# Third edge stage: the five additions of a batch at other places among VectorE's operations

### What is the reference?

```python
q, k, v = (qkv[:, 0], qkv[:, 1], qkv[:, 2])
score = jnp.einsum('ehd,ehd->eh', q[dst], k[src]) * SCALE
mx = jax.ops.segment_max(score, dst, num_segments=n)
ex = jnp.exp(score - mx[dst])
denom = jax.ops.segment_sum(ex, dst, num_segments=n)
attn = ex / denom[dst]
msg = attn[:, :, None] * v[src]
h_new = jax.ops.segment_sum(msg, dst, num_segments=n)
```

### Which lines change?

Only the tuple's value for the third stage differs:

```diff
-            DONE = (2, 3, 3, 4, 4) if dots else (0, 1, 2, 3, 4)
+            DONE = (0, 1, 1, 4, 5) if dots else (0, 1, 2, 3, 4)
```

### What did one profiled run look like?

One profiled execution on the slowest core, in us unless ns is written; L12 is line 12 of the kernel. 1 busy time (PEld: TensorE's weight loads), 2 busy tenths in 40 slices (PEclk: granted clock), 3 DMA queues, 4 the chain that ended last, 5 costly groups with the idle time before them and its releaser, 6 DMA issues. The chain is left out here.

```text
span 3496.2 us, 56508 instructions
## 1 busy us (share of the span) xinstructions
PE 2608.9 (75%) x12404; PEld 2110.9 (60%) x12405; DVE 2097.1 (60%) x4839; ACT 1229.9 (35%) x2826; POOL 1675.5 (48%) x1709
## 2 busy tenths in 40 slices
PE   4687888875887888637992558888888726599993
PEld 3566666654666666437992336666666515599993
DVE  4677777764777677564225648888888775511113
ACT  3333333333333333211330035666656312133331
POOL 0677777705777777102551037777777200022220
PEclk9677777786777677757996778888888866699997
DMA  4566666515666665043775157787877202355555
GB/s 95 157 161 153 160 156 159 144 32 143 156 157 155 156 155 148 25 157 114 212 210 120 56 163 232 229 232 225 233 221 229 85 5 108 119 182 183 182 181 145
DMA packets 211581, 536.17 MB, mean 153 GB/s; under 512 B 61729, under 2 KB 102028, under 8 KB 203331
## 3 DMA queue, kind: packets, MB, share of 16 engines
q0 software_dynamic: 96192, 284.94, 31.5%
q1 hardware_dynamic: 112643, 248.77, 22.9%
q10 hardware_dynamic: 2688, 1.82, 0.2%
HBM read 495.45 MB, written 39.94 MB: 153 GB/s over the span
## 5 line engine op out<-in xcount | busy, mean ns | idle before, releaser
L761 POOL DMA_INDIRECT e_rowbuf<-row_tab,e_idx x1440 | 1432.7, 995 | 822.8 <-DMA e_gates<-gate_tab 368.1
L128 PE MATMUL e_p_z<-e_rowbuf,e_hot 125*126 125x264 f32 (+2 forms) x2880 | 929.2, 479 | 23.7 <-DVE e_rowbuf L1027 17.1
L128 PEld LDWEIGHTS e_p_z<-e_rowbuf,e_hot 125*126 125x126 f32 x2880 | 648.5, 236 | 178.1 <-issue 40.3
L128 PE MATMUL e_p_q<-z,e_codet 125*125 x960 | 319.5, 496 | 75.9 <-issue 58.2
L833 ACT ACTIVATE e_zb<-e_p_z 30x264 f32<-30x264 f32 (+1 forms) x480 | 174.7, 379 | 517.7 <-PE e_p_z L128 514.4
L1561 ACT ACTIVATE x_ht<-x_p_h,x_pack 128x128 f32<-128x128 f32 x704 | 201.2, 368 | 439.2 <-PE x_p_h L128 439.2
L128 PEld LDWEIGHTS x_p_h<-x_xt,x_pack 128*128 128x128 f32 x2816 | 337.6, 194 | 6.0
L128 PE MATMUL x_p_h<-x_xt,x_pack 128*128 128x128 f32 x2816 | 338.0, 277 | 0.0
L128 PE MATMUL x_p_y<-x_w,x_ht 128*128 x1408 | 323.4, 379 | 0.0
L128 PEld LDWEIGHTS e_p_q<-z,e_codet 125*125 125x125 f32 x960 | 229.5, 249 | 138.1 <-issue 89.3
L1482 POOL DMA_INDIRECT y_tab<-x_yb,x_home x120 | 119.4, 995 | 395.8 <-DVE x_yb L1589 392.5
(11 more groups left out here) (294 smaller groups left out, 3026.7 us busy)
## 6 DMA issues: line engine op xcount, KB each, us to landing
e_codet<-code_tab SPq DMA_DIRECT2D x144, 610.4 KB
x_pack<-in_pack SPq DMA_DIRECT2D x56, 1030.0 KB, 5.2
x_pack<-in_pack SPq DMA_DIRECT2D x64, 516.0 KB, 3.6
e_rowbuf<-row_tab,e_idx POOLq DMA_INDIRECT x1440
x_got<-y_tab SPq DMA_DIRECT2D x20, 560.0 KB
x_w<-in_w SPq DMA_DIRECT2D x16, 512.0 KB, 9.5
x_w<-in_w SPq DMA_DIRECT2D x8, 1024.0 KB, 12.8
row_tab<-kv SPq DMA_DIRECT2D x26, 250.0 KB
```

The costliest lines, as they stand in the source:

```text
L128: return nc.tensor.matmul(*args, **kw)
L761: g.indirect_dma_start(out=rowbuf[k][:, q, 0:ATT[l]["ROW"]], out_offset=None, in_=row_tab[l], in_offset=bass.IndirectOffsetOnAxis(ap=idx[k ...
```

### How long did it take before?

| | |
|---|---|
| median of 3 runs | 3501.13 us (3500.22 to 3503.43) |
| profiled execution, its own time | 3497.91 us |
| span of the profiled execution | 3496.2 us |
| VectorE busy over the span | 2097.1 us (60%) |
| TensorE matmul busy over the span | 2608.9 us (75%) |
| GpSimd busy over the span | 1675.5 us (48%) |
| third edge stage, first and last addition | 2093.1 to 2771.9 us |

### Faster or slower?

The edit hardly moved the run time (-0.43%).

The changed kernel took 3485.86 us (median of 6 runs, 3484.85 to 3489.77) against 3502.01 us of the kernel before (6 runs, 3500.22 to 3506.02). The ratio is 0.9957, 95% interval 0.9945 to 0.9969: 16.2 us faster, where 28 us were forecast. The two profiled executions show a little less: spans of 3496.2 and 3488.0 us. A single execution of this kernel can lie some microseconds off its median, so sizes are taken from the timed runs, and the traces say where in a batch the time is.

The account below looks back on a forecast made before the run. VectorE's chain in the third edge stage was taken as the bound, GpSimd's gathers as a near second limit. Saving 0.70 us less 0.05 gives 0.65 us, times 47 batches 31 us, cut to 28: 3473 us, range 3458 to 3488.

Parts of the forecast that it names:

- VectorE, busy 87 of 100 us, has the longest chain and sets the batch: Third edge stage, 48 batches of about 14.2 us: VectorE runs the longest chain, busy 87.09 of 100 us, TensorE 83.83.
- An addition taken out of the chain saves 0.35 us, two of them 0.70 us: Additions behind the fourth reduction and behind the weighting leave VectorE's chain, saving 0.35 us each, 0.70 us a batch.
- The one taken from between the last reduction and the first scan counts nothing, as TensorE turns the scores meanwhile: Second addition taken from between the score sums: nothing counted, since TensorE's turning of the scores runs beside it.
- The two further additions behind the scan need 1.1 us, the wait there is 1.3 us in the mean, so they are nearly free: Three additions behind the second scan instead of one: 1.1 us inside the 1.3 us wait before L1016, free on average.
- The exponential's wait takes an addition for nothing: Before L1027, an addition costing 0.35 us fills a 0.34 us wait; 0.05 us charged together with those behind the second scan.
- GpSimd's gathers, 13.6 us for ten, are a second limit near by, worth 3 us of the forecast: Ten gathers need 13.6 us against 13.55 asked; part of the gain may become row waits, so 28 us taken, not 31.
- The way to slower, the additions delaying the subtraction by 0.5 us and GpSimd's limit taking the savings,: Three additions overrun the wait before L1016, delaying subtraction, weighting and gathers; GpSimd's limit takes the savings: 3510 us; slower 0.04.

### Why the prediction had the direction right and the gain too large

**The main cause.** The kernel became 16.2 us faster, where 28 us were forecast. The gain is what VectorE's chain lost at two places, 0.65 us a batch, less what it paid behind the second scan. The additions are made in fixed program order ahead of L1016, which reads the turned maxima, and with three of them at least 2.09 us pass from the second scan's start to L1016, whatever TensorE has ready. Before, with one addition, 24 of 46 batches needed less than 2.1 us. In the changed kernel VectorE reaches L1016 with the maxima already there, without any idle time, in 23 of 46; in such batches the additions, and not TensorE, set when the subtraction, the exponential and the weighting start. With two of the three left out the kernel took 3471.4 us instead of 3485.9; with one of them put back behind the last reduction it took 3475.4 us.

**VectorE, busy 87 of 100 us, has the longest chain and sets the batch: right.** The operations and their number are the same before and after, and the time follows the length of VectorE's chain: the changed kernel and the four tried beside it, one of which leaves out two additions, are all faster, by 4 to 30 us.

**An addition taken out of the chain saves 0.35 us, two of them 0.70 us: nearly right.** The stretch of the weighting fell by 0.31 us and that of the score sums by 0.35 us. The weighting's fell by 0.35 us in most batches; in 11 of 46 VectorE idles ahead of the next multiplications, 1.1 us each before and 1.2 us after, so part of the saving went into that wait. Moving this addition alone brought 14.5 us.

**The one taken from between the last reduction and the first scan counts nothing, as TensorE turns the scores meanwhile: nearly right in size, with another reason.** The median from the last reduction to the first scan fell by 0.13 us only (1.60 to 1.46). The rest went into a wait of VectorE for its own reduction, as this batch of the changed kernel shows:

```profile
2409.71 1.27 DVE L986 TENSOR_REDUCE e_sc<-e_prod 125x16 f32<-125x512 f32 x2
2411.39 0.44 DVE L956 TENSOR_TENSOR acc2x<-acc2x,e_zb 126x272 f32 x1 [0.41 <-DVE e_sc L986]
2411.75 0.66 DVE L1007 TENSOR_TENSOR_SCAN e_fw<-e_gates,e_p_turn 40x250 f32<-40x250 f32 x1
```

The first row holds the last two reductions. Before L1007 no idle time is noted, so the turned scores were there already. The mean did not fall at all, because TensorE was late in some batches (below).

**The two further additions behind the scan need 1.1 us, the wait there is 1.3 us in the mean, so they are nearly free: this is the step that failed.** The forecast named the overrun in batches with a short wait, but charged only 0.05 us for it and the exponential's wait together, by a mean set against a mean. The wait varied from batch to batch: before, the maxima came 2.2 to 3.2 us after the scores' turning where the granted clock was 1.00, and up to 4.2 us after it where the clock fell. Where the wait is longer than the additions, the surplus gives nothing back for the batches where it is shorter. Between TensorE's turning of the maxima (L907) and L1016 stood 0.29 us more than before, and leaving the two additions out gave back 14.5 us, 0.31 us a batch. The list of waits gave the longest, 2.5 us, beside the mean of 1.3, which was reason enough to look at single batches.

**A smaller term that the sum did not have: TensorE comes late.** TensorE's turning of the scores (L900) started more than 1.0 us behind the start of the last reduction in 11 of 46 batches of the changed kernel, in 5 before; that is 0.13 us in the mean. The windows and the timeline of the changed kernel around the worst case show why:

```profile
2486.30:2491.50 5.20, 5.20 (x14) 4.04 (x13) 5.20 (x7) 4.07 (x4) 3.38 (x3) 0.50 0.77 250
```

```profile
2485.69 6.76 PE L128 MATMUL e_p_q<-z,e_codet 125*125 x16
2492.29 4.75 PE L128 MATMUL e_p_z<-e_rowbuf,e_hot 125*126 125x272 f32 x20
2496.88 0.38 PE L900 MATMUL e_p_turn<-ident,e_sc 125*40 125x125 f32 x2
...
2497.29 0.67 DVE L1007 TENSOR_TENSOR_SCAN e_fw<-e_gates,e_p_turn 40x250 f32<-40x250 f32 x1 [0.92 <-PE e_p_turn L900]
```

Sixteen spreading products took 6.76 us, most of it at a granted clock of 0.50; at 1.00 sixteen of them took 3.72 us (2401.13 us, same trace); the 20 products behind them then ended at 2497.04 us (2492.29 + 4.75), TensorE had no gap before L900, and the scan waited 0.92 us. VectorE's shorter chain has used up TensorE's slack in such batches. How much of the 16.2 us this took is not isolated by a run of its own: in the four other kernels the mean from the last reduction to L900 was 0.93 (the addition in the exponential's wait alone), 0.97 (the three behind the scan alone), 1.02 (two behind the scan) and 1.03 us (two left out), against 0.93 before.

**The exponential's wait takes an addition for nothing: right.** From L1016 to the weighting (L1027) it stayed at 0.72 us, and the kernel with this part alone took 3487.2 us, almost the whole gain of the change.

**GpSimd's gathers, 13.6 us for ten, are a second limit near by, worth 3 us of the forecast: not seen.** Gathers took 1.05 us instead of 1.08 in the mean (370.4 us for 353, 373.9 us for 346), and between 2200 and 2700 us VectorE did not wait for rows. GpSimd itself waited for TensorE's products about as long as before (first line before, second after):

```profile
POOL e_rowbuf L761 <- PE e_p_z L128: 45.8, 85, 2.9
POOL e_rowbuf L761 <- PE e_p_z L128: 45.4, 82, 3.3
```

The batch had also been taken as 14.2 us, and it was 14.44 us in the mean, so the forecast saving of 0.65 us asked for 13.8 us and not 13.55. GpSimd's 45.4 us of waiting are 1.3 us a batch. The kernel with two additions behind the scan ran its batches in 13.83 us, nearer to the 13.6 us that ten gathers were said to need, and waited for rows 0.3 us in all between 2200 and 2700 us. Had the limit been there, that kernel could not have been 10.5 us faster than the changed one.

**The way to slower, the additions delaying the subtraction by 0.5 us and GpSimd's limit taking the savings,** had the first half of the mechanism right. The delay was 0.29 us in the mean, in about half of the batches, not enough to use up 0.65 us, and GpSimd's limit did not show.

### What carries over to other kernels?

Work moved into a wait is free only in the iterations whose wait is at least as long as the work. Read the wait iteration by iteration, put only what its shortest frequent case holds there, and spread the rest over other waits: here one addition in each of three places and two in a fourth, 3475 us, beat three in one place, 3486 us, with the same operations. A change made of several moves is worth splitting: tried alone, one addition put into a short wait that is there in every batch brought 14.5 of the 16.2 us, and the moves from the score sums to behind the scan brought 4 us, most of their saving being given back.

### What did the runs show of the hardware?

Two additions next to each other cost more than two apart. Behind the first one the second starts 0.55 to 0.69 us later when it waits for its signal (0.61 us at 2413.66 us and 0.69 us at 2414.35 us in the changed kernel), while an independent operation follows an addition after 0.35 to 0.36 us (2414.35 to 2414.71). The Trainium skill ("VectorE: DVE Perf Modes", The DRAIN you can't avoid) says of eight copies that a semaphore after each added nothing; here the profile notes 0.21 us of idle time for each addition that waits for the one in front of it. Where both stand, the measurement decides: in this kernel three adjacent additions pay that twice.
